# Token tower: the first outputs on ScalarE's queue, four tiles projected by gathers, fillers of the first round moved

## The edit

ScalarE issues the outputs in round 2 too, so that SyncE's first output is tile 14's, in place of tile 6's. Tiles 12 to 15 gather their projected values from `ptab` (16 more gathers, spread over steps 6 and 7 of round 0 and step 0 of round 1), in place of the direct product on TensorE. In step 0 the reciprocal root of the following FFN is made before the step's last gather of a refilled slot, and the statistics of a round's last tile move from the end of step 0 to the start of step 1. In round 0 the table's half blocks, the maximum for the dense scale and the low-rank products are spread otherwise over the steps.

```diff
-HALVES = {0: ([], [], [0, 1, 2, 3]), 1: ([4, 5], [], [6, 7]), 2: ([8], [], [9, 10, 11]), 3: ([12], [], [13, 14, 15]), 4: ([16], [], [17])}
-BLOCKS = {1: [2, 3], 2: [4, 5], 3: [6, 7], 4: [8]}
-DIRECT = {(0, 5): [8, 9], (0, 6): [10, 11], (1, 0): [12, 13, 14, 15]}
+HALVES = {0: ([], [], [0, 1]), 1: ([2, 3, 4], [], [5, 6]), 2: ([7], [], [8, 9, 10]), 3: ([11], [], [12, 13, 14]), 4: ([15], [], [16, 17])}
+BLOCKS = {0: [0], 1: [1, 2], 2: [3, 4], 3: [5, 6], 4: [7, 8]}
+DIRECT = {(0, 5): [8, 9], (0, 6): [10, 11]}
+PROJECTED = {(0, 6): [(4, 0), (5, 0), (6, 0), (7, 0)], (0, 7): [(j, q) for q in (1, 2) for j in (4, 5, 6, 7)],
+             (1, 0): [(-4, 3), (-3, 3), (-2, 3), (-1, 3)]}
...
-                    if r.end_late(k) and r.n >= 2:
+                    if r.end_late(k) and r.n >= 3:
                         tau = STEPS * (r.p - 1) + k - 2
                         sp.wait_ge(e_out, 2 * tau + 2)
                         sp.dma_start(out[bass.ds(tau * P, P), HV:VOCAB], oh[:, :]).then_inc(s_out_b, 16)
-                    if r.end_mm(k) and (r.n >= 2 or k == STEPS - 1):
+                    if r.end_mm(k) and (r.n >= 3 or r.n == 2 and k == STEPS - 1):
                         tau = STEPS * (r.p - 1) + k - 1
...
                         for t, q in r.early_tokens(k, part):
                             tokens(t, q)
+                        if part == T:
+                            for t, q in r.tiles(PROJECTED.get((r.n, k), [])):
+                                projected(t, q)
...
                             if t < 2 * STEPS:
                                 continue
+                            if r.ffn_first(k + 1) and k == 0 and part == T and (t, q) == r.gathers(k, T)[-1]:
+                                rstd("f", TPS, f_mv, f_ve, f_rs, STEPS * p + k)
...
-                    if r.ffn_first(k + 1) and k == 0:
+                    if r.ffn_first(k + 1) and k == 0 and not [t for t, q in r.gathers(k, T) if t >= 2 * STEPS]:
                         rstd("f", TPS, f_mv, f_ve, f_rs, STEPS * p + k)
...
-                    if r.n == 1 and k >= 2:
+                    if r.n in (1, 2) and tau >= 2:
                         act.wait_ge(e_out, 2 * (tau - 2) + 1)
                         nc.scalar.dma_start(out[bass.ds((tau - 2) * P, P), 0:HV], h2[k % 2][:, 0:HV]).then_inc(s_out[k % 2], 16)
...
                         weights_high()
-                        table_block(0)
-                        table_block(1)
...
-                    for i in r.lora_early(k):
-                        dense_high(i)
...
-                    if r.n == 1 and k >= 2:
+                    if r.n in (1, 2) and tau >= 2:
                         act.wait_ge(e_out, 2 * (tau - 2) + 2)
                         nc.scalar.dma_start(out[bass.ds((tau - 2) * P, P), HV:VOCAB], oh[:, :]).then_inc(s_out_b, 16)
                     if r.ffn(k):
                         for c in range(FC):
                             if r.ffn_first(k) and c == 2:
                                 last_high()
+                            for i in r.lora_early(k) if c == 2 else []:
+                                dense_high(i)
...
                     if r.first and k == 6:
-                        spread_max(2)
                         pe.wait_ge(s_mx, 2)
...
                         turn_max(dmaxp)
+                        spread_max(2)
...
                     if r.ffn_first(k):
                         z_ffn()
+                        for t in r.stats_at(0)[-1:]:
+                            tile_stats(t)
...
-                                if r.n == 2:
-                                    dve.wait_ge(s_gp[t % STEPS], 32)
-                            if r.n == 1:
-                                dve.wait_ge(s_dg, 2 + k)
+                                if r.n == 2 or r.n == 1 and k == 1:
+                                    dve.wait_ge(s_gp[t % STEPS], 64 * k + 32 * (r.n == 2))
+                            if r.n == 1 and k == 0:
+                                dve.wait_ge(s_dg, 2)
...
                         for i in r.lora_early(k):
                             lora_sum(i)
-                        if not r.ffn_first(k):
-                            low_halves(not (r.first and k == 1), True)
+                        if layers:
+                            scans()
                         for i in r.lora_early(k):
                             lora_low(i)
-                        if layers:
-                            scans()
```

More of the change, by code:

```diff
@@ L184, in program @@
         cm2, sm2 = S(108), S(112)
+        lmax = S(116, 2)
         def pcol(name, n=0, w=1):
@@ L434, in tokens, with sums @@
                 gather(G[:, t % RING, 0:VOCAB], tok_wt, idx_sb[:, t, q:q + 1], s_g[t % STEPS])
+            def sums(t):
+                return 64 if t >= 2 * STEPS and t % STEPS >= TPS else 0
             def projected(t, q):
@@ L444, in projected @@
                     pool.wait_ge(s_fill, t + 1)
-                after(pool, s_gp[t % STEPS], 16 * q)
+                after(pool, s_gp[t % STEPS], sums(t) + 16 * q)
                 gather(G[:, t % RING, VOCAB:WIDE], ptab[0:(q + 1) * (VOCAB + 1), :], idx_sb[:, t, q:q + 1], s_gp[t % STEPS])
@@ L456, in whole @@
                 if t < 3 * STEPS:
-                    pool.wait_ge(s_gp[t % STEPS], 32)
+                    pool.wait_ge(s_gp[t % STEPS], sums(t) + 32)
                 after(pool, s_g[t % STEPS], 64 * (t // STEPS) + 16 * q)
@@ L654, in last_high @@
                         act.wait_ge(l_zT, 2 * (p - 1) + k + 1)
+                        if r.n == 1 and k == 0:
+                            act.wait_ge(s_lad, VC)
                         if r.n >= 2:
@@ L1068, in weights_low, with largest_found @@
                 V.scalar_tensor_tensor(out=wol[:, :], in0=wof, scalar=wsc[:, 2:3], in1=woh[:, :], op0=ALU.mult, op1=ALU.subtract).then_inc(s_lo, 1)
-            def largest_known(n, dst):
+            def largest_found(n):
                 dve.wait_ge(s_mT, n)
@@ L1074, in largest_known @@
                 V.tensor_scalar(dg[0:3, 0:3], ident[0:3, 0:3], dg[0:3, 3:4], None, ALU.mult).then_inc(s_md, 1)
+            def largest_known(n, dst):
                 dve.wait_ge(s_mo, n)
@@ L1275, in body @@
                             stats_last()
+                        if r.first and k == 6:
+                            largest_found(2)
                         if layers:
@@ L1353, in lora_low, with largest_lora_b @@
                                                op0=ALU.mult, op1=ALU.subtract).then_inc(s_wlo, 1)
[L1355 to L1363, removed]
+                    def largest_lora_b(q):
+                        if q == 1:
+                            dve.wait_ge(s_bf, 16)
+                            chain(V.tensor_reduce(bmax, bias_row, AX.X, ALU.max, apply_absolute_value=True))
+                        dve.wait_ge(s_lb, 16 * (KC - q))
+                        chain(V.tensor_scalar(lb[q], lb[q], lw[:, q:q + 1], None, ALU.mult))
+                        chain(V.tensor_reduce(lmax[:, q:q + 1], lb[q], AX.X, ALU.max, apply_absolute_value=True))
+                        if q == 0:
+                            chain(V.tensor_tensor(dmaxp[:, 2:3], lmax[:, 0:1], lmax[:, 1:2], ALU.max))
                     def largest_lora_a():
@@ L1398, in body @@
                     if end and k == 0:
+                        low_halves(True, False)
                         for i in r.lora_early(k):
                             lora_sum(i)
-                        low_halves(True, False)
+                        if layers:
+                            scans()
                         for i in r.lora_early(k):
@@ L1424, in body @@
                         end_low()
-                        for t in r.stats_at(k)[-1:]:
-                            tile_stats(t)
+                        if not r.layers:
+                            for t in r.stats_at(k)[-1:]:
+                                tile_stats(t)
                     else:
@@ L1434, in body @@
                             weights_prepared()
+                            largest_found(1)
                             largest_known(1, wmax)
@@ L1439, in body @@
                             largest_known(2, dmax)
+                        if not r.ffn_first(k):
+                            low_halves(not (r.first and k == 1), True)
+                        if r.first and k == 6:
                             dense_scale()
@@ L1468, in body @@
                                 tile_stats(t)
-                            if k == 4:
-                                largest_lora_b()
+                            if k in (3, 4):
+                                largest_lora_b(4 - k)
                             if k == 5:
```

## The program it belongs to

```python
def tok(idx, W, b):                       # x: [16, 512] tokens
    x = contexts(idx, 1024, 4)            # the token and its three predecessors
    Wt = W.T.reshape(4, 1025, 1024)
    logits = b
    for k in range(4):
        logits = logits + Wt[k][x[..., k]]        # four gathered rows, summed
    return logits

def attn(x, ...):
    h = x @ Win.T + bin                   # 1024 -> 128
    for layer in range(4):
        y = silu(layernorm(h) * ln1_w + ln1_b)
        h = h + sconv(y) * sc_lin         # a complex decaying scan along the sequence
        y = silu(layernorm(h) @ W1.T + b1)        # 128 -> 512
        h = h + y @ W2.T + b2             # 512 -> 128
    return layernorm(h) @ Wout.T + bout   # 128 -> 1024

h = tok(x, tok_W, tok_b)
h = h + attn(layernorm(h), ...)
h = h + layernorm(h) @ W.T + bias + low_rank_update
```

## The kernel as it stood

| what | value |
|---|---|
| median of 3 runs | 1767.44 us |
| profiled execution, its own time | 1768.32 us |
| its span | 1766.1 us |
| TensorE busy | 1550.6 us (88%) |
| VectorE busy | 1342.6 us (76%) |
| GpSimd busy | 918.8 us (52%) |
| ScalarE busy | 528.6 us (30%) |
| gathers' queue, share of 16 transfer engines | 46.8% |

### Its profile

How to read it: one execution, slowest core, us unless ns; L and a number is a source line. 1 busy time by engine, 2 the same in 40 slices (tenths; PEclk the granted TensorE clock), 3 DMA queues, 4 the chain that set the end, 5 groups by cost and what they waited for, 6 DMA issues and landing times.

```text
span 1766.1 us, 21484 instructions
## 1 busy us (share of the span) xinstructions
PE 1550.6 (88%) x7059; PEld 805.8 (46%) x7059; DVE 1342.6 (76%) x3224; ACT 528.6 (30%) x723; POOL 918.8 (52%) x957
## 2 busy tenths in 40 slices
PE   3478867779986899989998999899989998999999
PEld 2344434344443445444544454445544554455444
DVE  7637486858875888888887888788978897877553
ACT  3222323333322333333332333333333332223200
POOL 5724554247773666556664666466656664322100
PEclk8699988899998999999999999999999999999999
DMA  9977996347964567747683777377747773000011
GB/s 225 228 254 217 297 228 129 94 116 146 214 133 99 99 133 141 152 88 141 135 158 69 148 136 158 68 153 143 151 80 136 144 148 72 24 25 25 30 42 48
DMA packets 82421, 230.76 MB, mean 131 GB/s; under 512 B 8572, under 2 KB 19076, under 8 KB 81416
## 3 DMA queue, kind: packets, MB, share of 16 engines
q0 software_dynamic: 39168, 146.82, 46.8%
q1 hardware_dynamic: 41416, 79.45, 12.4%
q10 hardware_dynamic: 1728, 3.15, 0.5%
HBM read 191.63 MB, written 54.55 MB: 139 GB/s over the span
## 4 chain that ended last, share of the span: by engine, by line
DVE 28%; PE 22%; DMA 20%; POOL 15%; issue 10%; ACT 4%; SPq 0%; POOLq 0%; DVEq 0%; ACTq 0%
DMA G<-comb_hi,idx_hi 5%; DVE conv L1325 5%; DMA out<-AR 5%; POOL G L426 4%; PE TF L916 4%; DVE st_e L1157 3%; DVE AR L1299 3%; PE FW L722 3%; POOL rs_c L476 3%; DMA G<-tok_wt,idx_sb 2%; POOL rs_f L476 2%; DMA G<-tok_w 2%; DVE ezT L1312 2%; DMA G<-ptab,idx_sb 2%; DMA G<-comb_lo,idx_sb 2%
## 5 line engine op out<-in xcount | busy, mean ns | idle before, releaser
L899 PE MATMUL FO<-we,ezT 128*128 128x512 f16 x1024 | 394.3, 385 | 0.0
L898 PE MATMUL FO<-we,ezT 128*128 128x512 f16 x1024 | 394.2, 385 | 0.0
L900 PE MATMUL FO<-we,ezT 128*128 128x512 f16 x1024 | 394.2, 385 | 0.0
L916 PE MATMUL TF<-fg,w 128*128 128x512 f32 x512 | 241.9, 595 | 0.0
L625 ACT ACTIVATE conv<-TC,par 128x512 f32<-128x512 f32 x64 | 49.8, 778 | 466.0 <-PE TC L722 466.0
L426 POOL DMA_INDIRECT G<-comb_lo,idx_sb x80 | 138.9, 1736 | 89.9 <-ACT G L554 37.2
L426 POOL DMA_INDIRECT G<-comb_hi,idx_hi x96 | 158.2, 1648 | 48.2 <-issue 26.0
L1325 DVE TENSOR_TENSOR_SCAN conv<-sm,conv 128x512 f32<-128x512 f32 x128 | 175.2, 1409 | 10.4 <-POOL conv L530 10.1
L426 POOL DMA_INDIRECT G<-tok_wt,idx_sb x80 | 132.1, 1651 | 75.0 <-DMA G<-tok_wt,idx_sb 42.4
L679 ACT ACTIVATE fg<-F1a,b1p,sm 128x512 f32<-128x512 f32 x128 | 99.5, 777 | 229.0 <-PE F1a L821 228.6
L1312 DVE SCALAR_TENSOR_TENSOR ezT<-FW,ezT 128x1024 f16<-128x1024 f32 x64 | 78.3, 1224 | 111.0 <-ACT ezT L684 110.7
(11 more groups left out here) (234 smaller groups left out, 2931.6 us busy)
## 6 DMA issues: line engine op xcount, KB each, us to landing
out<-AR SPq DMA_DIRECT2D x58, 256.0 KB, 4.2
out<-oh SPq DMA_DIRECT2D x58, 256.0 KB, 3.1
we<-tok_w SPq DMA_DIRECT2D x8, 1024.0 KB, 16.9
G<-tok_w SPq DMA_DIRECT2D x8, 1024.0 KB, 12.8
comb_hi<-tok_wt SPq DMA_DIRECT2D x6, 1024.0 KB
comb_lo<-tok_wt SPq DMA_DIRECT2D x6, 1024.0 KB
we<-ffn_wt SPq DMA_DIRECT2D x4, 1024.0 KB, 8.4
comb_hi<-tok_wt SPq DMA_DIRECT2D x2, 1028.0 KB
```

The lines of the kernel that those rows point to most:

```text
L898: mm(FO[:, o], zh, we[:, v, 0, o], start=v == 0, stop=False)
L899: mm(FO[:, o], zh, we[:, v, 1, o], start=False, stop=False)
L900: last = mm(FO[:, o], zl, we[:, v, 0, o], start=False, stop=v == VC - 1)
L916: return mm(TF[:, :], w2[:, Lf, c, :], fg[:, c, :], start=c == 0, stop=c == FC - 1)
```

## Forecast, written ahead of the run

It took two gaps in the chain of waits, in round 1 and at round 2's start, as what the change touches. 19 us firm plus 8 us made 27, from 1767.4 to 1740 us; 1722 to 1756 eight times in ten.

## Timing with the edit

The kernel now needs 1.0% more time.

The changed kernel takes 1782.51 us, the median of 4 runs (1780.75 to 1786.69), against 1766.82 us of the kernel before on the same chip (4 runs, 1764.19 to 1767.62): 15.7 us more, a ratio of 1.0102 with a 95% interval of 1.008 to 1.0125. The profiled execution has a span of 1779.0 us, 12.9 us more than before.

The account below looks back on a forecast made before the run.

Parts of the forecast that it names:

- The copies end at about 560 us, so GpSimd's first gather from the lower table starts 19 us sooner: Round 2, step 0: copies end at about 560 us, so that gather starts there instead of 579.1; 19 us, called firm.
- VectorE stands 34.5 us for an output queued behind the copies: Round 2, step 0: VectorE stands 34.5 us until tile 6's output lands at 570; ScalarE's queue takes it off the copies.
- 8 us more because the copies end sooner, with table work no longer crowding step 0, and because of the earlier reciprocal roots: Added to the 19 us: 8 us for copies ending sooner and for reciprocal roots moved ahead of the refilled gathers.
- strongest rival: Later table blocks delay the copies 25 us or more, gather near 585, 16 gathers add time: about 1774 us; slower 0.05.
- About 7 us net in round 1 from the products on TensorE replaced by gathers: Round 1, step 0: up to 13.4 us of tile projections leave the chain, less about 6 us for four more gathers.
- gains ahead of the copies: Whatever round 1 gains is lost again in waiting for the copies, unless these end sooner too.
- Nothing changes in the later rounds: From about 640 us on the steps repeat, and no change is expected there.

## Looking back

### Why the prediction was wrong

The forecast was 27 us faster, 1740 us; the kernel became 15.7 us slower, 1782.5 against 1766.8 us.

**The main cause.** Round 0 makes the projected table by a new schedule, with half blocks (each half of the products for 512 rows of the table) moved to later steps. The program lets a block's load start only when the half blocks two blocks earlier have been used, so the loads move too: block 5 was issued at 160.9 us in place of 151.6, and TensorE stood 9.4 us for it at the end of step 2, where it had stood 3.4 us in the kernel before. At 185 us a load lands in both kernels and TensorE goes on; in the kernel before it is block 6's, in the changed one block 5's, so the table is one block behind. The rest of round 0 comes later, and so do the copies that need the finished table, by 11.7 us at their start. The first sum of round 1 starts at 334.0 to 338.3 us in the four kernels measured with the new schedule and at 327.1 to 331.2 us in the six with the old one, whatever else differs between them. With the old schedule alone put back, the changed kernel took 1775.5 us: 7.0 of the 15.7 us, the largest cost measured, and in its trace the copies ended 10.2 us sooner. With the copies out of the way in both kernels (their 257-row pieces split), the change still cost 15.0 us, and the old schedule gave back 8.8 of them. The other 8.7 of the 15.7 us are not shown one by one; two candidates, the added gathers and the place of a reciprocal root, are sized below.

**What took the gains.** The copies of token rows into the lower table set the start of step 1 of round 2 in the changed kernel. There GpSimd waits 18.3 us for them, and in each of the four traces in which it waits for them (15.3 to 18.3 us in three, 2.4 us in the fourth) the first sum of step 1 starts 4.7 to 6.5 us after the copies' last packet (597.0 after 592.4, 586.9 after 582.2, 600.1 after 595.5, 589.8 after 583.3). What round 1 gains ahead of that is lost in the wait. Against the kernel before, the copies end 23.4 us later. The schedule put back took 10.2 us off, and the 16 added gathers taken out took 9.1 us off, as they share the transfer engines; the second was not settled in the time (1779.5 us, intervals that overlap).

Step by step:

- *The copies end at about 560 us, so GpSimd's first gather from the lower table starts 19 us sooner.* This failed, though the forecast called it firm. It was read from the transfers' share falling from 0.62 to 0.11. The copies ended at 569.0 us: in their tails they keep one of sixteen engines, a share of 0.06, which disappears in a mean. On the forecast's reading the gather at 579.1 us had 19 us to gain; it had 10, and with ScalarE issuing the outputs alone it gained 5 (574.2), as it then waited for a refill by ScalarE.
- *VectorE stands 34.5 us for an output queued behind the copies.* Wrong size. That is the transfer's time from issue to landing as a piece of the chain; the waits on VectorE show 7.9 us. With this part of the change alone the kernel took 1760.5 us, 6.8 us less than before. The mechanism was right, and the sign.
- *8 us more because the copies end sooner, with table work no longer crowding step 0, and because of the earlier reciprocal roots.* This step failed worst, with the wrong sign: the copies ended 23.4 us later, GpSimd stood 18.3 us for them, and the first sum of step 1 of round 2 came 12.9 us later instead of sooner. The forecast's strongest rival named this mechanism, loads held back by the table's later half blocks, with copies 25 us late or more and 1774 us; it had the whole of "slower", a chance of 0.05. That its 25 us are so near the 23.4 measured is in part luck: the schedule put back took off only 10.2 of them.
- *About 7 us net in round 1 from the products on TensorE replaced by gathers.* Right in sign, too large. The step from the first sum of round 1 to the second became 2.85 us shorter (45.85 us, 48.70 before); with the products alone put back it took 50.66 us, so the exchange is worth some 5 us there. Nothing of it reached the end, as the forecast itself said of gains ahead of the copies.
- *Nothing changes in the later rounds.* This failed in round 7. There the last gather of step 0 refills no slot but brings the fourth row of the round's last tile, for which step 1 waits, and the reciprocal root for the next FFN now stands ahead of it in GpSimd's order: the two first sums lie 37.4 us apart, 32.9 before and 33.0 with the old order; in all ten traces it is 36.8 to 37.4 with the new order and 32.5 to 33.0 with the old. In the time the old order was worth 5.8 us in one pair of kernels (1748.3 and 1742.5, copies split and old schedule in both). In the other pair the medians are alike (1782.5 and 1782.6), but they come from different groups of runs, and the ratios to the kernel before (1.0102 and 1.009) have intervals that overlap too far to tell 4 us from nothing. The step's length is shown; its worth in the total is not settled.

Without the copies' wait the account closes: the changed kernel at 1757.1 us, less 8.8 for the schedule and 5.8 for the root, comes to 1742.5, and the kernel before stands at 1742.1. There the remaining parts, among them the gathers for TensorE's products and ScalarE's issues, sum to nothing measurable. They may still be gains and losses that cancel: the first sum of step 1 of round 1 starts at 374.7 us in the kernel with all three edits (split, old schedule, old place of the root) against 377.0 in the kernel before with the split, but the same sum of round 2 at 563.1 against 561.5. No run isolates why, and none tests the moved statistics of a round's last tile, the maximum or the low-rank products by themselves.

The tail itself was in both kernels, and no part of the change touched it: the last piece of each position has 257 rows. Split into 256 and 1, it gave back 25.2 us in the kernel before (1742.1) and 25.4 us in the changed one (1757.1). The Trainium skill (DMA: Bandwidth & Descriptors, section "Why a DMA increments its semaphore by 16 and not by 1") says that a transfer is spread over the largest number of engines, at most 16, that divides the slowest dimension of both its source and its destination; 257 is prime, so that leaves one. The traces agree: a share of 0.06 at 26 GB/s while the tail runs alone, and copies issued in 66 and 70 us instead of 225 and 256 once split.

### What to carry to other kernels

Read the transfers' share of a stretch against one engine's part: a steady 0.06 of sixteen means that a single engine is at work, and a piece with a large prime row count, as 257 here, is the first thing to look for. Take a wait's size from the waits on the engine that stood, not from the length of a transfer in the chain. Before moving filler work later, list which loads wait for its buffers; and when a plan entry is reordered for "the last gather of a step", check what that entry is in the last round, where the list is cut short.

### What the runs showed of the hardware that was not expected

One engine copies 4 KB rows from memory to memory at one row per 0.16 us, 26 GB/s, when it has nothing else, which is 41 us for 257 rows. While gathers ran beside it, a tail's rate fell from 64 rows in 10 us to between 19 and 36, though each row still took about 0.17 us, so that one tail took up to 109 us (460 to 569 us in the kernel before). While a tail drains, the pieces queued behind it wait: single issues of a copy on SyncE's queue took up to 72 us in the kernel before and 93 us in the changed one, and tile 6's output, issued from 535.5 us, landed at 569.9 us, 1.0 us after the copies' last packet, while the mean share of the engines from 560 us on was 0.11.
